# Part of the transposes moved from TensorE to VectorE blocks and DMAs in a cross-attention and mixture-of-experts kernel

**Profiler page.** One profiled execution on the slowest core, in us unless ns is written; L12 is line 12 of the kernel. 1 busy time (PEld: TensorE's weight loads), 2 busy tenths in 40 slices (PEclk: granted clock), 3 DMA queues, 4 the chain that ended last, 5 costly groups with the idle time before them and its releaser, 6 DMA issues.

```text
span 802.8 us, 10922 instructions
## 1 busy us (share of the span) xinstructions
PE 767.4 (96%) x3886; PEld 648.9 (81%) x3886; DVE 592.1 (74%) x1174; ACT 449.4 (56%) x795; POOL 319.6 (40%) x256
## 2 busy tenths in 40 slices
PE   6999999999999999999999999999999999999982
PEld 5888887888878887888888888898988888888762
DVE  6437485875867757676478799999999989999622
ACT  3424323343233333334243799999899888889610
POOL 1000010337103461045423656556565676565440
PEclk9999999999999999999999999999999999999997
DMA  5961236222453225503284999999999999999988
GB/s 167 318 246 54 105 150 217 88 74 103 177 191 106 69 90 200 219 2 109 86 322 158 285 355 343 355 353 344 350 347 351 347 345 349 344 352 349 251 175 195
DMA packets 60292, 181.39 MB, mean 226 GB/s; under 512 B 7680, under 2 KB 8064, under 8 KB 56576
## 3 DMA queue, kind: packets, MB, share of 16 engines
q1 hardware_dynamic: 41184, 139.74, 46.5%
q0 software_dynamic: 19056, 40.98, 22.0%
HBM read 144.38 MB, written 43.92 MB: 235 GB/s over the span
## 4 chain that ended last, share of the span: by engine, by line
PE 59%; DMA 16%; DVE 10%; issue 5%; ACT 4%; POOL 4%; SPq 1%; POOLq 0%; DVEq 0%
PE bank L1097 8%; PE bank L1099 8%; PE bank L1098 8%; DMA raw<-expert_in 7%; DMA stage<-wvT_in 3%; PE scores L1097 3%; PE scores L1099 3%; PE scores L1098 3%; PE ps_gu L1097 3%; PE ps_gu L1099 3%; PE ps_gu L1098 3%; PE bank L904 3%; DMA second_sum<-product,idx_all 3%; DMA second_sum<-eo,idx_all 2%; PE ps_dn L1097 2%
## 5 line engine op out<-in xcount | busy, mean ns | idle before, releaser
L421 POOL DMA_INDIRECT table<-rows,slot x72 | 80.4, 1117 | 157.8 <-DVEq L831 114.1
L1482 DVE TENSOR_TENSOR gu_lo<-raw,gu_hi 128x768 fp32r<-128x768 f32 x126 | 120.3, 956 | 12.9 <-ACT gu_hi L1398 12.1
L1398 ACT ACTIVATE gu_hi<-raw 128x768 fp32r<-128x768 f32 x128 | 107.3, 841 | 10.9 <-DMA raw<-expert_in 10.6
L1097 PE MATMUL ps_gu<-gu_hi,xgT_hi 128*128 128x384 f32 x256 | 91.5, 357 | 0.0
L1099 PE MATMUL ps_gu<-gu_hi,xgT_lo 128*128 128x384 f32 x256 | 86.4, 337 | 0.0
L1098 PE MATMUL ps_gu<-gu_lo,xgT_hi 128*128 128x384 f32 x256 | 86.1, 336 | 0.0
L449 ACT ACTIVATE qT<-bank 128x512 fp32r<-128x512 f32 x32 | 19.2, 600 | 114.7 <-PE bank L1099 109.1
L1342 POOL DMA_INDIRECT xg<-x_rows,idx_all x39 | 47.4, 1216 | 42.3 <-DVEq L667 17.4
L454 ACT ACTIVATE pbuf<-scores,negmax 128x1024 f32<-128x1024 f32 x16 | 17.9, 1118 | 70.2 <-DVE negmax L604 70.2
L582 DVE TENSOR_TENSOR qT<-bank,qT 128x512 fp32r<-128x512 f32 x32 | 22.1, 690 | 47.1 <-ACT qT L449 47.1
L1350 POOL DMA_INDIRECT out_rows<-product,idx_all x25 | 41.3, 1651 | 31.6 <-DMA out_rows<-product,idx_all 14.5
(11 more groups left out here) (284 smaller groups left out, 2267.5 us busy)
## 6 DMA issues: line engine op xcount, KB each, us to landing
raw<-expert_in SPq DMA_DIRECT2D x64, 1024.0 KB, 13.6
rest<-rest_in SPq DMA_DIRECT2D x32, 256.0 KB, 10.0
x_rows<-pbuf SPq DMA_DIRECT2D x17, 256.0 KB, 2.3
stage<-wkT_in SPq DMA_DIRECT2D x4, 1024.0 KB, 4.9
stage<-ctxT_in SPq DMA_DIRECT2D x4, 1024.0 KB, 4.8
stage<-wvT_in SPq DMA_DIRECT2D x4, 1024.0 KB, 9.0
stage<-ctx_in SPq DMA_DIRECT2D x4, 1024.0 KB, 9.4
stage<-woT_in SPq DMA_DIRECT2D x4, 1024.0 KB, 4.9
```

What stands on the lines that cost most here:

```text
L421: pool.indirect_dma_start(out=table, out_offset=bass.IndirectOffsetOnAxis(ap=slot[:, i, k:k + 1], axis=0), in_=rows[:, i, k, :], in_offset ...
L1097: pe.matmul(out, still[0], moving[0], start=first, stop=False)
L1398: act.activation(gu[n % GU_SLOTS][0][part], gate_up_of(n, part), ACT.Copy).then_inc(weights_high, 1)
L1482: return dve.tensor_tensor(lo, x, hi.bitcast(F32), ALU.subtract)
```

**Starting point.**

- Time, median of 3 runs: 806.75 us (806.72 to 806.81)
- The profiled execution: time / span: 804.55 / 802.8 us
- TensorE busy: 767.4 us (96%)
- VectorE busy: 592.1 us (74%)
- ScalarE busy: 449.4 us (56%)
- DMA, over the span: 235 GB/s
- TensorE transposes of exponentials and second norms, x192: 25.3 us busy
- TensorE transposes of normalised rows and logits, x76: 10.0 us busy

**Reference program.**

```python
xn = layernorm(x)
k = concat([ctx, xn @ wk.T]); v = concat([ctx, xn @ wv.T])
attn = softmax((xn @ wq.T) @ k.T * D ** -0.5)
x = x + (attn @ v) @ wo.T
x = x + moe(layernorm(x))      # 64 experts, top 6, and a shared expert
```

**Modification.** The exponentials of tiles 0 and 1 and the normalised rows no longer pass TensorE and PSUM. VectorE transposes them in blocks of 32 by 32 (`block_pair`, and the loop behind `layernorm_apply`); DMAs from two queues, SyncE's and ScalarE's, move the blocks to their partitions in the low parts (`move_pair`, 16 DMAs per batch in pieces of 256 bytes; `move_xnT`, 16 in pieces of 512 bytes); ScalarE copies the high part from there and VectorE subtracts it in place. x is loaded in quarters, so that the blocks come out in the order wanted. TensorE runs both remaining score tiles first, then v1, the transposes of tile 2, v2, those of tile 3 and v3. On ScalarE the exponential of tile 3 comes behind the wait for the pair's moves and the four copies. The count of the chosen experts becomes a tree of additions instead of four reductions, and the positions' products are written to an unused part of `pT`.

```diff
@@ groups_of
-        [("pT", n) for n in range(6)] + [("v", 1), ("pT", 6), ("pT", 7), ("v", 2), ("v", 3)]
-        + [("av", 0), ("av", 1)] + [("xnT", 0), ("xnT", 1)] * nxt + [("av", 2), ("av", 3)]
-        + [("xnT", 2), ("xnT", 3)] * nxt + [("wo", i) for i in range(NT)]
+        [("v", 1), ("pT", 4), ("pT", 5), ("v", 2), ("pT", 6), ("pT", 7), ("v", 3)]
+        + [("av", m) for m in range(C)] + [("wo", i) for i in range(NT)]
...
+    def move_pair(queue, b, first, past):
+        queue.wait_ge(x2T_stored, b * 32 + 32)
+        queue.wait_ge(pair_blocked, 2 * b + 2)
+        for a in range(first, past):
+            for q in range(QUADS):
+                here = pair_blocks[a * SQ:(a + 1) * SQ, :, :, :].rearrange("p (c q) t j -> p q c (t j)", q=QUADS)
+                queue.dma_start(plain(pT[1])[q * SQ:(q + 1) * SQ, :, a * P:a * P + 2 * SQ],
+                                here[:, q, :, :]).then_inc(pair_moved, 16)
+
+    def move_xnT(queue, b, first, past):
+        queue.wait_ge(group_full, place(b, True, ("v", C - 1)) + 1)
+        queue.wait_ge(xn_blocked, (b + 1) * NT)
+        for a in range(first, past):
+            for q in range(QUADS):
+                here = blocks[a * SQ:(a + 1) * SQ, :, :, :].rearrange("p (c q) t j -> p q c (t j)", q=QUADS)
+                queue.dma_start(plain(tokens_of(a)[1][q * SQ:(q + 1) * SQ, :, :]),
+                                here[:, q, :, :]).then_inc(xnT_moved[a], 16)
...
@@ sync, body
+            move_pair(sp, b, 0, 2)
+            sp.wait_ge(pair_moved, (b + 1) * 16 * QUADS * QUADS)
             sp.dma_start(res[:, :, :], x_v[b]).then_inc(res_loaded, 16)
             if more:
-                for name in ("ctxT'", "wq'", "wk'"):
+                load_item(b, more, "ctxT'", b + 1)
+                move_xnT(sp, b, 0, 2)
+                for name in ("wq'", "wk'"):
...
@@ scalar, body
-            act.wait_ge(x2T_stored, b * 32 + 32)
-            h(("pT", 0), ("pT", 1))
+            high_item(b, more, "ctx")
+            move_pair(act, b, 2, QUADS)
             exp(b, 2)
-            h(("pT", 2), ("pT", 3))
-            high_item(b, more, "ctx")
+            act.wait_ge(pair_moved, (b + 1) * 16 * QUADS * QUADS)
+            for part in range(4):
+                hi, lo = pair_of(part)
+                act.activation(hi, plain(lo), ACT.Copy).then_inc(pair_high, 1)
             exp(b, 3)
-            h(("pT", 4), ("pT", 5), ("v", 1), ("pT", 6), ("pT", 7), ("v", 2), ("v", 3))
+            act.wait_ge(rows_ready, 2 * b)
+            h(("v", 1), ("pT", 4), ("pT", 5), ("v", 2), ("pT", 6), ("pT", 7), ("v", 3))
...
+            h(("av", 0))
+            if more:
+                move_xnT(act, b, 2, QUADS)
+            h(("av", 1))
...
@@ vector
+        def block_pair(b):
+            dve.wait_ge(base_stored, b * 16 * NT + 16 * NT)
+            for i in range(2):
+                dve.wait_ge(exp_done, b * NT + i + 1)
+                dve.transpose(pair_blocks[:, :, i, :], pbuf[:, i, :].rearrange("p (k j) -> p k j", j=SQ)
+                              ).then_inc(pair_blocked, 1)
...
                 if n == 0:
                     maximum(b + 1, 1)
+                    block_pair(b + 1)
...
@@ tensor, body
-            pT_of(0)
             scores_of(b, 2)
-            pT_of(1)
             scores_of(b, 3)
+            project(b, more, ("v", 1), pace=True)
             pT_of(2)
-            project(b, more, ("v", 1), pace=True)
+            project(b, more, ("v", 2), pace=True)
             pT_of(3)
-            project(b, more, ("v", 2), ("v", 3), pace=True)
+            project(b, more, ("v", 3), pace=True)
...
+            pe.wait_ge(pair_low, 4 * b + 4)
...
-                if more and m == 1:
-                    next_xnT(0, 1)
-            if more:
-                next_xnT(2, 3)
...
-                taken(b, more, ("xnT", NT - 1))
+                pe.wait_ge(xnT_low, (b + 1) * QUADS)
```

More of the change, by code:

```diff
@@ L42 @@
 OVER = float(1 << 20)
+SQ = 32
+QUADS = P // SQ
 BANKS = 4
@@ L124, in attention_and_router @@
     x2T = tuple(h[:, 0:C, :] for h in pT)
+    unused = [pT[0][:, C + m // 4, (2 * (m % 4) + 1) * E:(2 * (m % 4) + 2) * E] for m in range(2 * K)]
     pbuf = sb("pbuf", [P, 2, KV])
@@ L127, in attention_and_router @@
     xn = sb("xn", [P, NT, D])
+    blocks = pbuf[:, :, :].rearrange("p a k -> p (a k)").rearrange("p (d t j) -> p d t j", t=NT, j=SQ)
     logitsT = xn[0:E, 0, :]
@@ L135, in attention_and_router @@
     res = sb("res", [P, NT, D])
+    pair_blocks = res[:, :, :].rearrange("p i d -> p (i d)").rearrange("p (k t j) -> p k t j", t=2, j=SQ)
     before = sb("before", [P, P], BF16)
@@ L199, in attention_and_router @@
     xn_ready = sem("xn_ready")
+    xn_blocked = sem("xn_blocked")
+    pair_blocked = sem("pair_blocked")
+    pair_moved = sem("pair_moved")
+    pair_high = sem("pair_high")
+    pair_low = sem("pair_low")
+    xnT_moved = [sem(f"xnT_moved{a}") for a in range(QUADS)]
+    xnT_high = sem("xnT_high")
+    xnT_low = sem("xnT_low")
     scores_full = sem("scores_full")
@@ L240, in attention_and_router @@
     ctx_v = t["ctx"].rearrange("(b i p) d -> b p i d", b=B, p=P)
+    x_quads = t["x"].rearrange("(b a i j) d -> b a j i d", b=B, a=QUADS, j=SQ)
     weight_source = {"wq'": t["wqT"], "wk'": t["wkT"], "wv'": t["wvT"], "wo": t["woT"],
@@ L274, in split_dest @@
             i, c = n // 2, (n % 2) * 4
-            return tuple(h[:, c:c + 4, i * P:(i + 1) * P] for h in pT)
-        to = {"q": qT, "k": kT, "v": v, "av": qT}[kind]
+            return tuple(by_quads(h)[:, c:c + 4, :, i * SQ:(i + 1) * SQ] for h in pT)
+        if kind == "av":
+            return tuple(h[:, n, :].rearrange("p (i a j) -> p a i j", i=NT, a=QUADS) for h in qT)
+        to = {"q": qT, "k": kT, "v": v}[kind]
         return tuple(h[:, n:n + 1, :] for h in to)
@@ L282, in split_source, with tokens_of, by_quads, pair_of @@
     def split_source(key, group):
-        inner = P if group[0] in ("xnT", "x2T", "pT") else 512
-        return bank_of(key, group).rearrange("p (c n) -> p c n", n=inner)
+        if group[0] == "av":
+            return bank_of(key, group).rearrange("p (a i j) -> p a i j", a=QUADS, i=NT)
+        if group[0] == "pT":
+            return bank_of(key, group).rearrange("p (c a j) -> p c a j", a=QUADS, j=SQ)
+        inner = P if group[0] in ("xnT", "x2T") else 512
+        return bank_of(key, group).rearrange("p (c n) -> p c n", n=inner)
+    def tokens_of(a):
+        return tuple(h[:, :, a * P:(a + 1) * P] for h in xnT)
+    def by_quads(h):
+        return h[:, :, :].rearrange("p c (a s) -> p c a s", a=QUADS)
+    def pair_of(part):
+        return tuple(by_quads(h)[:, part * 2:part * 2 + 2, :, 0:2 * SQ] for h in pT)
+    def move_pair(queue, b, first, past):
[14 more added lines that the diff above has]
+                                here[:, q, :, :]).then_inc(xnT_moved[a], 16)
     def sync(sp, before_last_rows):
@@ L304, in body @@
             load_item(b, more, "ctx", b)
+            if more:
+                if b:
+                    sp.wait_ge(chosen_ready, b)
+                    sp.wait_ge(router_exp, b * 2 * NT)
+                else:
+                    sp.wait_ge(group_taken, place(0, "first", ("xnT", NT - 1)) + 1 + BANKS)
+                for a in range(QUADS):
+                    sp.dma_start(xn[a * SQ:(a + 1) * SQ, :, :], x_quads[b + 1, a]).then_inc(x_loaded, 16)
             load_item(b, more, "wo")
-            if more:
-                sp.wait_ge(group_taken, b * PER + len(FIRST) + BANKS)
-                sp.dma_start(xn[:, :, :], x_v[b + 1]).then_inc(x_loaded, 16)
-            sp.wait_ge(base_stored, b * 16 * NT + 16 * NT)
+            move_pair(sp, b, 0, 2)
+            sp.wait_ge(pair_moved, (b + 1) * 16 * QUADS * QUADS)
             sp.dma_start(res[:, :, :], x_v[b]).then_inc(res_loaded, 16)
             if more:
-                for name in ("ctxT'", "wq'", "wk'"):
+                load_item(b, more, "ctxT'", b + 1)
+                move_xnT(sp, b, 0, 2)
+                for name in ("wq'", "wk'"):
                     load_item(b, more, name, b + 1)
@@ L414, in body @@
                     pool.wait_ge(rows_ready, 2 * b + i // 2 + 1)
-                if i == 2 and b + 2 < B:
-                    first_norm((b + 1) * (NT + 1) + 1)
                 for k in range(K):
+                    if i * K + k == 9 and b + 2 < B:
+                        first_norm((b + 1) * (NT + 1) + 1)
                     turn = i * K + k - AT_ONCE
@@ L472, in body @@
                 high_item(b, more, "sg")
-            h(("av", 0), ("av", 1))
+            h(("av", 0))
             if more:
-                h(("xnT", 0), ("xnT", 1))
+                move_xnT(act, b, 2, QUADS)
+            h(("av", 1))
+            if more:
                 high_item(b, more, "ctxT'")
+                h(("av", 2))
+                for a in range(QUADS):
+                    act.wait_ge(xnT_moved[a], (b + 1) * 16 * QUADS)
+                    hi, lo = tokens_of(a)
```

(66 more changed lines are left out.)

**Outcome.** New time over old: 0.9901, so faster.

The kernel with the change takes 797.44 us (median of 5 runs, 797.26 to 801.92), against 806.72 us before (805.88 to 806.81): a ratio of 0.9901, with a 95% interval of 0.9875 to 0.9926. The profiled execution took 801.92 us, the longest of the five, with a span of 800.2 us, so its trace shows more loss than a middling run.

The account below looks back on a forecast made before the run. TensorE was taken to bound the attention, busy 89.60 of 90 us. From 806.75 us, 12.2 for removed transposes came off and 4 for new waits were added: about 798.5; predicted 798 us, range 791 to 808.

Parts of the forecast that it names:

- the 12.2 that the prediction had for 112: TensorE in the attention: 112 transposes removed, each eight worth about 0.87 us, or 12.2 us in all.
- The new wait: TensorE before it needs the fourth exponential and a drained bank: 0 to 3 us per batch, some 4 us in all.
- the landing time: The pair's moves in 256-byte pieces, sixteen transfers from two queues: estimated 6 to 11 us, with about 8 us available.
- the slack: Normalised rows: blocks, moves and splits run beside three values-times-weights groups and the output projection, over 20 us.
- The experts follow: After the attention: the experts should simply start earlier by what the attention wins.

**Why the prediction was right.**

**The cause of the measured gain.** The kernel takes 797.4 us instead of 806.7, 9.3 us less, because TensorE sets the pace of the attention (it was busy for 89.6 of 90 us) and the change takes 112 matmuls off it; what stands behind them comes earlier, the experts too. With only the pair of exponentials moved off TensorE (64 transposes) the kernel took 798.9 us against 805.3 before; with only the normalised rows moved (48 transposes), and their statistics early, 801.0 against 805.7. The two gains, 6.5 and 4.7 us, are 0.10 us for each transpose either way (the 95% intervals of the ratios give 4.0 to 8.6 and 3.8 to 6.6 us). The prediction had 0.109 us, from the step of 0.79 us that eight transposes made between two matmuls and the slower matmul behind them. Together they are 11.1 us of the 12.2 that the prediction had for 112; and in the kernel with the clearing stores put behind the first moves, where nothing stops TensorE in the first batch, the attention ends 11.1 us earlier (395.54 against 406.67 us). The new order is not needed for it: the rows' gain comes with the projections of values where they had been before. The order by itself, with every transpose still on TensorE, was not run.

The tree of additions for the count of the experts is in every changed kernel, so no run measures it alone. TensorE's waits for that count before the change, from 40 to 420 us (us in total, times, longest):

```profile
PE bank L1051 <- DVEq L803: 0.6, 3, 0.2
```

After the change there are none, so what the tree can have saved TensorE directly is 0.6 us in all.

**The new wait: right in sum, wrong in its place.** The prediction put a wait of 0 to 3 us into each batch, 4 us in all, because it took the landing of the 256-byte pieces to depend on their size alone: 6 to 11 us, with room for about 8. In the second to the fourth batch they land 8.5 to 9.0 us after their issue in two profiles, and TensorE waits 0.0 to 0.5 us. In the first they take 12.1 us, and 13.0 in a second profile; TensorE stands for 3.6 and 4.4 us; behind the first of these stops its granted clock falls to 0.50, 1.2 of 2.4 GHz, which costs 1.7 us more. What holds the moves up is traffic that only the first batch has: 4 MB of clears in SyncE's queue, with the loads of ctx, x and wo behind them. With the clears put behind the first moves, these landed after 8.3 us, the stop was gone, and the kernel took 795.1 us where the whole change took 799.2 on that chip. The clears alone do not do it: with only the pair moved off TensorE they go out 2.4 us earlier and x comes in one load, and the pair lands after 8.2 us without a stop.

So the one wrong step is the landing time, which the prediction took from a megabyte in an idle queue (3.9 us) and scaled by the size of the pieces, without asking what else is in flight when the moves go out. The scale was misread too: that megabyte is a store that goes in pieces of 8 KB, not 2 KB. The packets of the kernel before from 216.6 to 220 us, which that store (issued at 216.58 us) and the next one fill:

```profile
DMA packets 142, 1.11 MB, mean 325 GB/s; under 512 B 7, under 2 KB 7, under 8 KB 7
```

That the sum came out right in the trace is luck: 5.3 us in one batch happen to be close to the 4 us that the prediction spread over four. Both traces of the whole change are of the slowest execution in their set (801.9 and 801.1 us, medians 797.4 and 799.2), so what the stop costs a middling run is known only from the medians, as 4.0 us. The whole change was 9.3 us faster than before in the result and 6.2 us faster when it was timed again (799.2 against 805.3), so the gain itself is known to some 3 us.

The Trainium skill, in "DMA: Bandwidth & Descriptors", section "Issuing engines are not separate DMA queues", says that transfers started by different engines run on the same 16 DMA engines and interleave. The trace agrees with it: half of the moves went out from ScalarE's queue, where no large load stood, and the pair as a whole still landed 12.1 us after its issue.

**The normalised rows: the slack was there, but not for free.** The prediction gave their chain over 20 us beside the values' groups. In the whole change it nearly fits: one wait of 0.43 us is left, in front of the output projection of the first batch. But half of the rows' moves are issued from ScalarE's queue, eight in 5.3 to 7.1 us, ahead of the splits of the second group of values. With only the rows moved and their statistics taken behind the splits of the last two projections of values instead of before them, TensorE waited 1.1 and 2.0 us in front of the output projection of the second batch and lost 1.7 us more to a lower clock (0.66 over 5 us), and the kernel with the rows alone took 810.6 us, 5.2 more than before. With the statistics earlier, so that the moves went out 2.5 us sooner against TensorE's work, it took 801.0. The slack that counts is not the rows' own but that of the work behind them in the same queue.

**The experts follow.** The prediction let them start earlier by what the attention wins, and they do. In the profiled execution the attention ended 5.8 us earlier, and 3.2 us of that were lost again behind it. The times of one kernel, before or after, spread by 3 us and more from run to run (803.9 to 807.4 us before), and a single profile of before cannot tell whether this is more than that spread. That stays open. Open too is why the clears go out 2.4 us later in the whole change than with only the pair moved; 1.4 us of it is the landing of the store that they wait for (9.2 against 7.8 us), which came out as differently (9.2 and 7.6 us) in two kernels whose programs are the same up to there.

**What to carry to other kernels.**

A transpose on a saturated matmul engine is worth the time by which it delays the next matmul (0.10 us here) and no more, and moving it pays if the longer path that replaces it (blocks, moves, copy, subtraction) ends before the buffer is wanted; lay the sum out backwards from that point, for the first pass too, where the start-up's transfers are still in flight. A transfer that is wanted soon can land late while large ones issued earlier are still in flight, even if it goes out from another queue; move what nobody needs yet, like a clear, behind it. Issuing DMAs costs the issuing engine's queue time, so look at what stands behind them in it.

**What the runs showed of the hardware.**

Moves of 256-byte pieces between partitions ran at less than half the rate of loads. Two stretches after the change: in the second batch one that holds the moves and some rows of the table's scatter, and in the first batch one that holds the load of `res`, in pieces of 2 KB:

```profile
158.00:160.00 2.00, 2.00 (x10) 1.69 (x9) 1.69 (x8) 0.00 (x0) 1.40 (x2) 1.00 0.87 170
...
70.00:71.00 1.00, 0.00 (x0) 0.00 (x0) 0.43 (x1) 1.00 (x4) 0.00 (x0) 1.00 1.03 391
```

The moves ran at 170 GB/s with the DMA engines 87% busy, the load at 391 GB/s. The Trainium skill says in "DMA: Bandwidth & Descriptors", section "Why small descriptors are slow (HBM only)", that transfers between SBUF and SBUF do not suffer from small packets. These moves go from SBUF to SBUF and were slow all the same, but that does not refute it: each of them also reads and writes 32 partitions only, and no run here tells the two apart.

The issue of one of these 64 KB moves took 0.59 to 1.56 us of a queue, 0.62 and 0.64 us in the median on SyncE and ScalarE, and eight on each of two queues took 5.2 us at the least, not much less than the data itself (1 MB at 170 GB/s would be 6.2 us).
